# A reordered expert part: where the shares, the gate, its chain and a new row's split stand

**Profile.** How to read it: one execution, slowest core, us unless ns; L and a number is a source line. 1 busy time by engine, 2 the same in 40 slices (tenths; PEclk the granted TensorE clock), 3 DMA queues, 4 the chain that set the end, 5 groups by cost and what they waited for, 6 DMA issues and landing times.

```text
span 1419.6 us, 27615 instructions
## 1 busy us (share of the span) xinstructions
PE 1380.6 (97%) x7374; PEld 1030.6 (73%) x7374; DVE 1044.3 (74%) x2934; ACT 1060.9 (75%) x2432; POOL 653.2 (46%) x892
## 2 busy tenths in 40 slices
PE   6999999999999999997999999999999999999997
PEld 4666666676666666664678887788878888788886
DVE  5767778686877778674777776777778777777776
ACT  5777777777777777774678777878777877777785
POOL 5566666666666666655332323233232323233232
PEclk9999999999999999998999999999999999999999
DMA  7000000000000000000010111111011101121111
GB/s 190 3 1 2 1 1 0 1 0 1 0 1 0 0 1 0 1 2 1 30 60 30 60 48 59 35 55 60 30 67 38 60 30 60 38 67 50 41 60 45
DMA packets 37923, 43.60 MB, mean 31 GB/s; under 512 B 13717, under 2 KB 19402, under 8 KB 37834
## 3 DMA queue, kind: packets, MB, share of 16 engines
q1 hardware_dynamic: 37690, 42.29, 9.4%
q10 hardware_dynamic: 144, 0.39, 0.1%
HBM read 40.31 MB, written 2.36 MB: 30 GB/s over the span
## 4 chain that ended last, share of the span: by engine, by line
PE 78%; issue 8%; DVE 6%; ACT 4%; POOL 3%; SPq 1%; DMA 0%; DVEq 0%; POOLq 0%
PE bank L472 11%; PE bank L506 10%; PE bank L488 9%; PE bank L593 6%; PE bank L610 6%; PE bank L608 6%; PE bank L609 6%; PE bank L595 6%; PE bank L594 6%; PE bank L416 4%; PE bank L418 4%; PE bank L417 4%; ACT hid_hi L751 2%; POOL cur L1193 1%; ACT bank L746 1%
## 5 line engine op out<-in xcount | busy, mean ns | idle before, releaser
L1003 DVE TENSOR_TENSOR hid_lo<-bank,hid_hi 128x512 fp32r<-128x512 f32 x512 | 343.3, 688 | 153.2 <-ACT hid_hi L751 153.2
L746 ACT ACTIVATE bank<-bank,biasT 128x512 f32<-128x512 f32 x512 | 342.4, 675 | 124.0 <-PE bank L595 122.1
L1193 POOL TENSOR_TENSOR cur<-cur,share 128x512 f32<-128x512 f32 x128 | 165.2, 1291 | 496.0 <-DVE share L1011 495.8
L1129 POOL TENSOR_SCALAR prob<-prob,rinv 128x256 f32<-128x256 f32 (+3 forms) x512 | 262.6, 537 | 196.0 <-DVE rinv L831 196.0
L818 DVE CUSTOM_DVE_ANT_0 neg_s<-bank,mask 128x256 f32<-128x256 f32 (+3 forms) x512 | 224.5, 487 | 135.6 <-PE bank L472 130.8
L690 ACT ACTIVATE prob<-neg_s,negmax 128x256 f32<-128x256 f32 (+3 forms) x512 | 282.7, 556 | 38.2 <-DVE negmax L818 38.1
L751 ACT CAST hid_hi<-bank 128x512 fp32r<-128x512 f32 x512 | 297.4, 619 | 0.0
L593 PE MATMUL bank<-cur_hi,w_hi 128*128 128x512 f32 x512 | 204.7, 400 | 4.2 <-DVE hid_lo L1003 3.2
L608 PE MATMUL bank<-hid_hi,w_hi 128*128 128x512 f32 x512 | 200.8, 392 | 1.4 <-DVE share L1011 1.3
L610 PE MATMUL bank<-hid_hi,w_lo 128*128 128x512 f32 x512 | 200.5, 392 | 0.0
L595 PE MATMUL bank<-cur_hi,w_lo 128*128 128x512 f32 x512 | 200.2, 391 | 0.0
(11 more groups left out here) (132 smaller groups left out, 1969.1 us busy)
## 6 DMA issues: line engine op xcount, KB each, us to landing
cwb<-expert_weights SPq DMA_DIRECT2D x128, 256.0 KB, 3.7
expert_weights<-cwT SPq DMA_DIRECT2D x128, 2.0 KB
out_x<-x_sb SPq DMA_DIRECT2D x8, 256.0 KB, 2.3
w_raw<-in_L_ffn_W SPq DMA_DIRECT2D x1, 1024.0 KB, 13.1
prob<-in_L_attn_Q_w SPq DMA_DIRECT2D x1, 512.0 KB, 5.8
prob<-in_L_attn_K_w SPq DMA_DIRECT2D x1, 512.0 KB, 7.4
prob<-in_L_attn_V_w SPq DMA_DIRECT2D x1, 512.0 KB, 4.4
prob<-in_L_attn_O_w SPq DMA_DIRECT2D x1, 512.0 KB, 5.7
```

Of the source, the lines that this page charges most:

```text
L746: nc.scalar.activation(ps[c][:, :], ps[c][:, :], ACT.Gelu_apprx_tanh, bias=biasT[:, b1:b1 + 1]).then_inc(act_hid, 1)
L1003: nc.vector.tensor_tensor(hid_lo[n % 2][:, c, :], ps[c][:, :], hid_hi[n % 2][:, c, :].bitcast(F32), ALU.subtract).then_inc(dve_lo, 1)
```

**Starting point.**

| what | value |
|---|---|
| median of three executions | 1417.73 us (1417.34 to 1420.3) |
| the profiled execution | 1421.35 us, span 1419.6 us |
| busy over the span: PE, DVE, ACT, POOL | 97%, 74%, 75%, 46% |
| 1050 to 1150 us: PE, DVE, ACT, POOL busy | 99.87, 77.77, 79.45, 31.03 us |
| matmuls of `hidden` (L593 to L595) and `expert` (L608 to L610) | 512 each line, 391 to 400 ns of one |
| gelu L746, cast L751, `low` L1003 | 675, 619, 688 ns of one |
| granted TensorE clock, mean | 0.994 of full speed |

**Reference program.**

```python
def _more_forward(x, Wg, bg, W1, b1, W2, b2):      # E, R, TOPK = 4, 4, 2; H = 128, F = 512
    cur = x
    for r in range(R):
        flat = cur.reshape(-1, h)
        logits = flat @ Wg[r] + bg[r]
        vals, idx = jax.lax.top_k(logits, TOPK)
        w = jax.nn.softmax(vals, axis=-1)
        cw = jnp.sum(jax.nn.one_hot(idx, E, dtype=flat.dtype) * w[..., None], axis=1)
        hmid = jax.nn.gelu(jnp.einsum('nh,ehf->enf', flat, W1) + b1[:, None, :])
        y = jnp.einsum('enf,efh->enh', hmid, W2) + b2[:, None, :]
        out = jnp.einsum('ne,enh->nh', cw, y)
        cur = cur + out.reshape(b, s, h)
    return cur
...
x = x + gb * _L0_ffn_ref(h, ...)                   # h: layer norm of x, modulated
```

**Modification.**

- VectorE: `shares` of the unit before last stands at the head of a unit, ahead of its `low`s, except in units 2 and 6, where it stays at the end. The gate's chain is spread over three units: parts 0, 1 and 2 in unit 3 (or 7), parts 3, 4 and 5 in the next, `weights` at the head of the one after.
- TensorE: the gate's two matmuls stand ahead of the `hidden` of unit 3 (or 7) instead of behind it.
- ScalarE: the tanh stands at the head of unit 1 (or 5). A new row is copied a second time, earlier, into the new tile `upcoming`.
- GpSimd: a new row is split from `upcoming` instead of from `cur`, that of row 0 in unit 5 instead of 6.

```diff
@@ -119,6 +119,7 @@
 
         dve_waited = sem("dve_waited")
         pool_waited = sem("pool_waited")
+        act_waited = sem("act_waited")
 
 
         ld_c = sem("ld_c")
@@ -292,6 +293,7 @@
             th = sb(ctx, "th", [P, TILES, E])
             cw2 = sb(ctx, "cw2", [P, 32])
             cwT = [sb(ctx, f"cwT{k}", [P, 32]) for k in range(ROWS)]
+            upcoming = sb(ctx, "upcoming", [P, S])
             fin = [sb(ctx, f"fin{k}", [P, S]) for k in range(ROWS)]
 
 
@@ -309,6 +311,7 @@
         act_hi = sem("act_hi")
         act_tanh = sem("act_tanh")
         act_cur = sem("act_cur")
+        act_next = sem("act_next")
 
         dve_hi = sem("dve_hi")
         dve_lo = sem("dve_lo")
@@ -629,11 +632,11 @@
                         finish(1, pb - 1)
                     if last and n == LAST:
                         finish(0, pb)
-                    hidden(n, q)
                     if n == E - 1:
                         gate(1, r, q)
                     if n == LAST and not final:
                         gate(0, 0 if last else r + 1, q + 1)
+                    hidden(n, q)
 
                     if opening and n == 1:
                         project(B - 1, PAIRS - 1)
@@ -760,20 +763,31 @@
                     act.wait_ge(dve_fin, (pb - 1) * ROWS + k + 1)
                 else:
                     act.wait_ge(dve_item["h2"], k + 1)
+                act.sem_inc(act_waited, 1)
                 nc.scalar.copy(cur[k][:, :], cur_all[:, bass.ds((pb * ROWS + k) * S, S)]).then_inc(act_cur, 1)
+
+            def bring(k, pb):
+
+                act.wait_ge(pool_clo, pb * (R * ROWS) if k else (pb - 1) * (R * ROWS) + 1)
+                act.sem_inc(act_waited, 1)
+                nc.scalar.copy(upcoming[:, :], cur_all[:, bass.ds((pb * ROWS + k) * S, S)]).then_inc(act_next, 1)
 
             def body(pb, r, q, first, last):
                 for n in range(UNITS):
+                    if n % E == 1:
+                        gate_tanh(n, q)
                     gelu(n, q, 0)
                     gelu(n, q, 1)
                     high(n, q, 0)
-                    if n % E == 1:
-                        gate_tanh(n, q)
                     gelu(n, q, 2)
                     high(n, q, 1)
                     gelu(n, q, 3)
                     high(n, q, 2)
                     high(n, q, 3)
+                    if first and n == 0 and there(pb - 1):
+                        bring(1, pb)
+                    if last and n == 4 and not isinstance(pb, int):
+                        bring(0, pb + 1)
                     if first and n == 2 and there(pb - 1):
                         load(1, pb)
                     if last and n == 6 and not isinstance(pb, int):
@@ -1021,6 +1035,25 @@
                 xr = x_sb[:, bass.ds((pb * ROWS + k) * S, S)]
                 nc.vector.tensor_tensor(xr, ps[7][:, :], xr, ALU.add).then_inc(dve_res, 1)
 
+            def shares_behind(n, q, opening):
+
+                if n >= 2:
+                    shares(n - 2, q)
+                elif not opening:
+                    shares(n + UNITS - 2, q - 1)
+
+            def gate_of(n, r, q, last):
+
+                if n == E - 1:
+                    return 1, r, q
+                if n == LAST:
+                    return 0, 0 if last else r + 1, q + 1
+                return None
+
+            def final_gate(n, final):
+
+                return final and n == LAST
+
             def body(pb, r, q, first, last):
                 opening = first and not there(pb - 1)
                 final = last and isinstance(pb, int)
@@ -1028,9 +1061,20 @@
                     if opening and n == 0:
                         gates(0, r, q, 0)
                         split_second_weights()
+                        gates(0, r, q, 1)
+                        gates(0, r, q, 2)
+                    if n % E == 1:
+                        weights(n, q)
+                    if n % E != 2:
+                        shares_behind(n, q, opening)
+                    coming = gate_of(n, r, q, last)
+                    if coming and not final_gate(n, final):
+                        gates(*coming, 0)
                     low(n, q, 0)
+                    if coming and not final_gate(n, final):
+                        gates(*coming, 1)
                     if n % E == 0:
-                        gates(n // E, r, q, 1)
+                        gates(n // E, r, q, 3)
                     if first and n == 2 and there(pb - 1):
                         finish(1, pb - 1)
                     if first and n == 3 and there(pb - 1):
@@ -1039,23 +1083,17 @@
                         finish(0, pb)
                     if last and n == LAST:
                         result(0, pb)
-                    if n % E == 1:
-                        weights(n, q)
                     low(n, q, 1)
+                    if coming and not final_gate(n, final):
+                        gates(*coming, 2)
                     if n % E == 0:
-                        gates(n // E, r, q, 2)
+                        gates(n // E, r, q, 4)
                     low(n, q, 2)
                     if n % E == 0:
-                        gates(n // E, r, q, 3)
+                        gates(n // E, r, q, 5)
                     low(n, q, 3)
-                    if n % E == 0:
-                        gates(n // E, r, q, 4)
-                    if n >= 2:
-                        shares(n - 2, q)
-                    elif not opening:
-                        shares(n + UNITS - 2, q - 1)
-                    if n % E == 0:
-                        gates(n // E, r, q, 5)
+                    if n % E == 2:
+                        shares_behind(n, q, opening)
 
                     if opening and n == 1:
                         gate_attention(B - 1)
@@ -1067,10 +1105,6 @@
                         normalise(B - 1, norm2, mv2, rstd2, pool_rstd2, dve_norm2)
                     if opening and n == 5:
                         modulate2(B - 1, ps[7])
-                    if n == E - 1:
-                        gates(1, r, q, 0)
-                    if n == LAST and not final:
-                        gates(0, 0 if last else r + 1, q + 1, 0)
 
             dve.wait_ge(pe_pv, B * PAIRS)
             dve.wait_ge(act_chi, 1)
@@ -1179,12 +1213,12 @@
             step(B, 1)
 
 
-            def split(k, q):
+            def split_cur(k, q, src):
 
                 pool.sem_inc(pool_waited, 1)
-                nc.gpsimd.tensor_scalar(cur_hi[k][:, :], cur[k][:, :], 1.0, 1.0, ALU.mult, ALU.mult).then_inc(pool_chi, 1)
+                nc.gpsimd.tensor_scalar(cur_hi[k][:, :], src, 1.0, 1.0, ALU.mult, ALU.mult).then_inc(pool_chi, 1)
                 pool.wait_ge(pool_chi, q * ROWS + k)
-                nc.gpsimd.tensor_tensor(cur_lo[k][:, :], cur[k][:, :], cur_hi[k][:, :].bitcast(F32), ALU.subtract).then_inc(pool_clo, 1)
+                nc.gpsimd.tensor_tensor(cur_lo[k][:, :], src, cur_hi[k][:, :].bitcast(F32), ALU.subtract).then_inc(pool_clo, 1)
 
             def add(n, q):
                 k = n // E
@@ -1194,15 +1228,18 @@
 
             def split_added(k, q):
                 pool.wait_ge(pool_cur, q * UNITS + (k + 1) * E)
-                split(k, q + 1)
+                split_cur(k, q + 1, cur[k][:, :])
 
             def split_new(k, pb):
-                pool.wait_ge(act_cur, pb * ROWS + k + 1)
-                split(k, pb * R)
+                pool.wait_ge(act_next, (pb - 1) * ROWS + k + 1)
+                pool.wait_ge(pe_hid, pb * (R * UNITS * FC) - (ROWS - 1 - k) * E * FC)
+                split_cur(k, pb * R, upcoming[:, :])
 
             def body(pb, r, q, first, last):
                 for n in range(UNITS):
                     if n >= 2:
+                        if first and n % E == 2:
+                            pool.wait_ge(act_cur, pb * ROWS + n // E + 1)
                         add(n - 2, q)
                     elif not (first and not there(pb - 1)):
                         add(n + UNITS - 2, q - 1)
@@ -1216,7 +1253,7 @@
                         round_weights(0 if last else r + 1)
                     if n == 5 and not last:
                         split_added(0, q)
-                    if n == 6 and last and not isinstance(pb, int):
+                    if n == 5 and last and not isinstance(pb, int):
                         split_new(0, pb + 1)
                     if n == 3 and first and not there(pb - 1):
                         root2(B - 1)
@@ -1231,7 +1268,8 @@
 
             pool.wait_ge(dve_wg, 1)
             round_weights(0)
-            split_new(1, 0)
+            pool.wait_ge(dve_item["h2"], 2)
+            split_cur(1, 0, cur_all[:, S:2 * S])
             pool.wait_ge(ld_ffn, 16 * (3 + TILES))
             for i, e in enumerate(POOL_SPLITS):
                 w = slice(e * F, (e + 1) * F)
```

**Outcome.** Run time went down by 0.91%.

The changed kernel takes 1406.86 us (median of four executions, 1405.58 to 1408.5), the kernel before, timed beside it, 1417.53 us. The ratio is 0.9909, with a 95% interval of 0.9891 to 0.9926; on 1417.5 us that is 12.9 us less (10.5 to 15.4). The two medians differ by 10.7 us, which lies in the same interval. The profiled execution took 1406.45 us and spans 1404.5 us, where that of before spanned 1419.6 us.

What follows compares the result with a forecast made beforehand. TensorE was taken to set the pace in the expert part, one matmul starting every 0.23 us. The terms 9.5 + 5.2 + 0.5 - 1 gave about 14 us less: 1403.5 us, between 1400 and 1410 us.

Steps and rivals of the forecast that it cites:

- 9 to 10 us: Expert part: 31 waits of `hidden` for `low`, 0.34 us each, 10.5 us in all, shrink to almost nothing, gaining 9 to 10 us.
- the new row's split: Gate matmul at a new row: three waits of 1.80 us, 5.4 us, taken almost whole; 5.2 us in the sum.
- The end: End of the kernel: the share of unit 5 comes before the last lows, worth at most 1 us, 0.5 in the sum.
- the allowance of 1 us for new stalls: ScalarE's six added 128x512 copies and more work ahead of `low` in units 3 and 7: 1 us lost to stalls.
- The way to the slower side: Work ahead of `low` in units 0, 4, 3, 7 delays the next `hidden`: 0.6 us x 32 gates, 19 us, 1422 us; slower: 0.03.

**Why the forecast held, and which of its terms did not.**

The main cause of the gain is that the gate's chain ends earlier. Before, a row's gate cost TensorE about 0.3 us: one `hidden` waited for `low`, because ScalarE had first to wait about 1 us for the end of VectorE's chain, with its casts queued behind the tanh. With the chain spread over three units, its last part ahead of the last `low`, and the tanh and `weights` at the head of the next unit, these waits are gone. A router step (eight units, from the start of unit 0's first matmul to the next such start) without a new row takes 44.53 instead of 45.12 us, 0.59 us x 16 steps = 9.4 us. The forecast said 9 to 10 us. With only the new row's split added to the kernel before, the plain steps stayed at 45.1 us, so it is not the split. Which of the chain, the tanh, `weights` and the earlier gate does it alone was not tried.

The forecast named the wait, but not what made the chain late. In the kernel before, a share stood ahead of the chain's last part. It took 0.75 us, and it released an addition of GpSimd beside which the chain's last operation, `gap`, took 1.08 to 1.17 us in 31 of 32 cases, as many as there were waits; in the changed kernel it takes 0.18 us, 32 times. An estimate from this: those 0.9 us are most of the 1 us that the tanh waited, and more than the 0.3 us that a gate cost, so moving that one share behind the chain might have gained much of the 9.4 us. This was not tried. With all shares put back to the end of their units, the plain steps stayed at 44.5 us and the kernel took 0.9914 of the time before, the change as a whole 0.9909; but in that kernel the shares come behind the whole chain and not inside it. It shows that the head of a unit is no better than the end, not that the old place was harmless.

The second cause is the new row's split, forecast at 5.2 us. With `cur_lo` (the low part of a new row) early, the gate no longer waits, and with this part alone added to the kernel before, a step with a new pair fell from 47.5 to 45.6 us, three times 1.9 us, 5.7 us. The time of that kernel fell only to a ratio of 0.9981, because its opening was longer; with GpSimd's first split started as late as before, it gave 0.9955, 6.4 us. The early split is also what lets the gate stand earlier at all: with the early gate kept and the split of the later rows undone, the kernel took 1437.35 us in one execution, 19 us more than before, as the gate waited 19.5 us in six places and TensorE's clock was halved behind five of them.

The end was forecast at 0.5 us, at most 1, and brought 1.6 us, more than the most that was allowed. The last `expert` no longer waits 1.3 us for the share of unit 5, and the slower matmul start behind it goes too. (The last step is 1.8 us shorter, but 0.2 us of it stay when the shares are put back.)

The largest error is in the allowance of 1 us for new stalls, and in what it was for. The stalls feared, from work ahead of `low` in units 3 and 7 and from ScalarE's six copies, are nowhere: every plain step takes 44.53 or 44.54 us. Two others, not foreseen, cost 4.4 to 4.9 us by the steps:

- The share at the head of unit 0 stands first behind the jump back of the outer loop, and VectorE idles there for 2.64 us before it starts. The kernel before was held up there too: its first operation, `low`, started 0.68 and 0.41 us behind the end of the cast that it waits for, where it starts 0.03 us behind it in the other steps. But most of the idle time fell where `low` had to wait for ScalarE anyway. Now the share is late, the lows and the chain behind it are late, and TensorE loses 1.4 us at each of two jumps, 2.8 us. VectorE's timeline in the changed kernel:

```profile
...
899.89 1.28 DVE L1017 TENSOR_TENSOR hid_lo<-bank,hid_hi 128x512 fp32r<-128x512 f32 x2
903.81 0.75 DVE L1025 SCALAR_TENSOR_TENSOR share<-bank,biasT,cwb 128x512 f32<-128x512 f32 x1 [2.64 <-issue]
904.48 0.68 DVE L1017 TENSOR_TENSOR hid_lo<-bank,hid_hi 128x512 fp32r<-128x512 f32 x1
905.08 1.02 DVE L987 TENSOR_TENSOR eq<-eq,earlier 128x64 f32<-128x64 f32 x1
...
```

  and TensorE's, which waits in three chunks running:

```profile
...
906.31 0.39 PE L598 MATMUL bank<-cur_hi,w_lo 128*128 128x512 f32 x1
907.02 0.50 PE L596 MATMUL bank<-cur_hi,w_hi 128*128 128x512 f32 x1 [0.32 <-DVE hid_lo L1017]
...
```

  With unit 0's share behind the lows again, VectorE still idles there, now put down to the cast. Its `low` starts 0.61 and 0.56 us behind the cast's end, and this costs nothing, as both steps are back at 44.53 us (timeline of the kernel with both faults mended):

```profile
...
898.12 1.28 DVE L1017 TENSOR_TENSOR hid_lo<-bank,hid_hi 128x512 fp32r<-128x512 f32 x2
901.99 0.69 DVE L1017 TENSOR_TENSOR hid_lo<-bank,hid_hi 128x512 fp32r<-128x512 f32 x1 [2.59 <-ACT hid_hi L754]
...
```

- In the opening, GpSimd's first split starts 0.17 us ahead of the first gate matmul instead of 0.81 us behind it, and VectorE's operations beside it are slower (two subtractions 2.71 instead of 1.85 us); from the first gate to unit 2 takes 17.10 instead of 14.99 us, 2.1 us. Part of this is TensorE's clock, which fell to 0.50 a second time behind a wait for `low` of 2.69 us: 15 matmuls start 0.43 us apart there, 7 before, each 0.2 us more than at full clock. In two kernels in which only that first split was made to wait for ScalarE's copy again, and to read it, the stretch fell from 18.5 and 18.6 to 15.0 us, without a second fall of the clock and with 11 such matmuls. How the 2.1 us divide between the slower operations and the clock stays open. On the changed kernel alone this was not tried; with it and the other two places put back, the whole first step took 50.67 instead of 52.31 us, 1.6 us.

Mending both gave a ratio of 0.9879 (0.9860 to 0.9899), 17.1 us less than before. The change brought 12.9 us, so the two cost about 4 us by the times, whose intervals just overlap, and 4.4 to 4.9 us by the steps. The same accounts for the forecast: 9.4 + 5.7 + 1.6 less 4.4 to 4.9 is about 12 us, against a forecast of about 14 and a measured 12.9 (10.5 to 15.4) by the ratio, 10.7 by the medians. So the time came out in the range with two sizes wrong: the end brought 1 us more than forecast, and the stalls cost 3 to 4 us more. The way to the slower side, lows pushed past the next `hidden` at each of 32 gates, did not happen at any plain step; it did at the two jumps, by another delay.

The difference between the two profiled spans, 15.1 us, is larger. It has three more parts, none of them forecast: eight matmuls at half clock behind the first new pair of the profiled execution of before, 1.6 us; a wait ahead of them of 2.10 us, where the other two such waits were 1.64 and 1.67 us, 0.4 us; and the first gate matmul, which came 0.6 us earlier after the change.

**What to carry to other kernels.**

When one engine is busy all the time, count its steps between two like points in the trace: equal steps show that a rearrangement has no hidden cost in them, and an odd one shows where it has. In an in-order stream, the operation right behind a long loop's jump should be one that has to wait anyway; here one that others wait for soon cost 1.4 us per jump. Look at the length of each small operation in a dependent chain as well as at its place: here one took 1.1 us instead of 0.18 us beside another engine's work. Moving a gate earlier is worth only what its inputs allow, so the producer has to move first: with the early gate and the late split together, the kernel was 19 us slower than before.

**What the runs showed of the hardware.**

- Behind the jump back of the outer loop VectorE stood idle 2.64 and 2.67 us, with all its inputs ready. In the kernel before, and in those with unit 0's share behind its lows, the first `low` there starts 0.41 to 0.93 us behind the end of its cast, and 0.03 us at every other step, the jump back of the shorter inner loop included. The DMA view of the changed kernel, 900.5 to 903.9 us, at the first outer jump, shows only instruction traffic, two packets, and none at all from 923 to 928 us, where no jump lies, and from 944 to 950 us, around a jump of the inner loop:

```profile
...
DMA packets 2, 0.02 MB, mean 5 GB/s; under 512 B 0, under 2 KB 0, under 8 KB 0
## 3 DMA queue, kind: packets, MB, share of 16 engines
q14 instruction: 2, 0.02, 1.4%
...
```

  That these packets are VectorE's is inferred. The Trainium skill, page "Runtime: NRT & Kernel Launch", section "Instruction fetch mechanics", says that a taken branch whose target is outside the window held on chip has to fetch its page by DMA before execution goes on; the trace agrees with it, with 2.6 us for such a stall of VectorE.

- VectorE's subtraction of two 128x512 tiles in SBUF is slowed by GpSimd's work in SBUF: two of them took 1.86 us or 2.71 us by when GpSimd's first split began (and which tile it read), and a 128x64 comparison took 1.17 us beside GpSimd in the opening and 0.23 us later. `gap`, on 128x16, took 1.08 to 1.17 us beside GpSimd's addition and 0.18 us without it. The Trainium skill, page "SBUF — State Buffer", section "SBUF: two separate sides", says that a VectorE operation with two SBUF inputs and a GpSimd operation that reads SBUF take a shared port pair in turn, each for its whole length. The traces agree with it: each of the 31 slow `gap` of the kernel before starts while an addition of GpSimd runs and ends 0.03 us behind it. They do not show the lock itself.

- After a wait of 4.33 us TensorE's granted clock was 0.50 for some 3 us, so that a wait can cost more than its length: the kernel with six waits of 19.5 us in all was about 30 us longer than the one without them, and 8 us of this are some forty matmuls at the lower clock. Behind one of the six, of 2.13 us, the clock did not fall.
